# Reordering the first loads of a fused layer's middle pipeline on eight Trainium2 cores

## The chip, the cores and the metric

The kernel runs on the 8 cores of one Trainium2 chip, each core on its own batch row of 2048 tokens. The metric is the device time in microseconds of the slowest core. The cores do not wait for one another in the part that is changed.

## The reference, cut to what matters

Two post-norm layers are computed on x of shape (8, 2048, 1024). Layer 0 is a gated delta-rule attention followed by a ternary linear map on Hadamard-rotated, 4-bit quantised activations; layer 1 is a local attention and a quantised gated MLP.

```python
o = o * rsqrt(mean(o * o, -1) + 1e-5) * o_norm_w * silu(gate)   # per head, 16 heads of 128
x = layernorm(x + (o.reshape(B, T, 2048) @ o_proj_w.T) @ out_proj_w.T)
xq = quantize_activations(x @ H)                 # H: 1024 x 1024 Hadamard
x = layernorm(x + einsum('bsi,oi->bso', xq, ternary(weight)))
q, k, v = x @ Wq + bq, x @ Wk + bk, x @ Wv + bv  # then local attention
x = layernorm(x + local_attention(q, k, v))
x = layernorm(x + bitlinear(silu(bitlinear(x, w_gate)) * bitlinear(x, w_up), w_down))
```

## The kernel before, in words

The program is a sequence of stages. The first projects and scans layer 0's attention and leaves the heads' outputs and gates in HBM. The middle pipeline, the stage with the names that begin in `mb_`, takes these to the inputs of layer 1's attention. The last stage does the attention and the MLP. On core 0 the middle pipeline begins at about 993.6 us of the profiled execution and its last blocks overlap the last stage near 1490 to 1530 us.

The middle pipeline works on 16 blocks of 128 tokens (NT = 16). For block a the vector engine normalises and gates the outputs (`on_sb`, product called "o2"), SyncE's queue transposes them by a DMA transpose into `oT_sb`, and TensorE multiplies by `opw_sb` ("OP", L1632), then, after ScalarE's copy `y_sb` (L1769 and L1776), by `outw_sb` ("OU", L1624). After a layernorm come the Hadamard product with `hpm_sb` ("H"), quantisation, the ternary weights `tern_sb` ("F"), the scaling by the row `fsc_sb` (L1924), another layernorm, the value weights `wv_sb` ("V") with the bias row `bvb_sb` (L1906), and the product with `wa_sb` ("T"). In iteration s the engines take block s-1 through OP and OU, block s-2 through H and F, and block s-3 through V and T; each engine's order is written out by hand.

Besides, the pipeline turns layer 1's MLP weights into ternary fp8, in 96 pieces of 512 KB through five buffers `wr_sb`: GpSimd's queue loads a piece, GpSimd scales it (L1514), ScalarE takes the sign (L1738, two pieces at each of three places of an iteration, the first of them before the copy `y_sb`), and GpSimd's queue stores it.

At the head, before block 0, TensorE makes 16 products "A" of query and key weights (L1598) that the vector engine and ScalarE copy into `wa_sb` in turn (L1831, L1841, L1745), then short bias products (L1607). The vector engine waits for `ld_small` ahead of L1834, between the first and the second four of its copies; `ld_small` counts four loads: two of `bqk_sb`, `bvb_sb` and `fsc_sb`. It scales `opw_sb` in place (L1844) after its last copy. GpSimd's queue issues `opw_sb`, four pieces of `wr_sb` (1 to 4), `outw_sb`, `hpm_sb` and `wv_sb`, and, once the bias products are done, piece 0. SyncE's queue issues the rows of block 0 (`on_sb`, `gl_sb`), the four small loads, the residual `r_sb` of block 0, then the transpose of block 0, the transpose of `tern_sb`, and only then the rows of block 1.

Of the kernel before, what the change touches and what calls it, by code (L numbers as in the profile page):

```python
# [121 lines left out]
def program(T, tables):  # L122
# [27 lines left out]
    d_bv1 = dram_in("bv1", (1, 1024))  # L150
# [25 lines left out]
    s_fq = scr("s_fq", (1024, 1024))  # L176
    s_fsc = scr("s_fsc", (1, 8, 128), F32)
    s_v1 = scr("s_v1", (128, NT, 1024))
    s_wop = scr("s_wop", (128, 16 * 1024))
    s_wout = scr("s_wout", (128, 8 * 1024))  # L180
# [10 lines left out]
    def sig(name, step=1):  # L191
        sigs.append(Sig(es.enter_context(nc.semaphore(name)), tables.setdefault(name, {}), step))
        return sigs[-1]
# [92 lines left out]
    st_fq = [sig(f"ffw_stored{i}", 16) for i in range(2)]  # L286
    st_fsc = sig("fsc_stored", 16)
# [413 lines left out]
    ld_tern = sig("tern_moved", 16)  # L701
# [757 lines left out]
    st_q1 = (sig("t_stored0", 16), sig("t_stored1", 16))  # L1459
    st_v1 = (sig("v1_stored0", 16), sig("v1_stored1", 16))  # L1460
    ld_small = sig("small2_loaded", 16)
    ldwr = [sig(f"wr_loaded{i}", 16) for i in range(NWR)]
    stw8 = [sig(f"w8_stored{i}", 16) for i in range(NW8)]

# [28 lines left out]
    def mb_pool(G):  # L1493
        ac, pe = AC["mb"], PE["mb"]
        scan_over(G)
        G.wait_ge(*stwb.end())
        G.dma_start(out=opw_t, in_=s_wop).then_inc(*wmb["op"].done())

        def load(i):
            G.dma_start(out=wr_t[i % NWR], in_=W_SRC[W_TERN[i][0]][:, wcols(i)]).then_inc(*ldwr[i % NWR].done(i))  # L1500

        for i in range(1, NWR):
            load(i)
        G.dma_start(out=outw_t, in_=s_wout).then_inc(*wmb["out"].done())
        G.dma_start(out=hpm_t, in_=d_hpm[:, :]).then_inc(*wmb["hpm"].done())
        G.dma_start(out=wv_t, in_=s_wv1).then_inc(*wmb["v1"].done())
        G.wait_ge(*PE["mb"]("uc"))
        load(0)
        G.wait_ge(*VE["mb"]("winv"))
        for i in range(len(W_TERN) + 2):  # L1510
            if i < len(W_TERN):
                w = W_TERN[i][0]
                G.wait_ge(*ldwr[i % NWR](i))
                G.tensor_scalar(wr_t[i % NWR], wr_t[i % NWR], thr_t[:, w:w + 1], M23, OP.mult,  # L1514
                                OP.add).then_inc(*POOL.done("wy", i))
            j = i - 2
            if j >= 0:
                G.wait_ge(*ac("w8", j))
                G.dma_start(out=W_DST[W_TERN[j][0]][:, wcols(j)],
                            in_=w8_t[j % NW8]).then_inc(*stw8[j % NW8].done(j))  # L1520
                if j + NWR < len(W_TERN):
                    load(j + NWR)

    def mb_sync(Y):
        pe, ve, ac = PE["mb"], VE["mb"], AC["mb"]
        scan_over(Y)

        def load_row(c):
            b = c % 2
            if c >= 2:  # L1530
                Y.wait_ge(*ld_oT[b](c - 2))
            Y.dma_start(out=on_t[b], in_=s_o[:, c, :, :]).then_inc(*ldo[b].done(c))
            if c >= 2:
                Y.wait_ge(*ve("o2", c - 2))
            Y.dma_start(out=gl_t[b], in_=s_gate[:, c, :]).then_inc(*ldg[b].done(c))

        def load_res(c):
            if c >= 2:
                Y.wait_ge(*ve("x2", c - 2))
            Y.dma_start(out=r2_t[c % 2], in_=xtok[c * CC:(c + 1) * CC, :]).then_inc(*ldr[c % 2].done(c))  # L1540

        load_row(0)
        Y.dma_start(out=bqk_t[:, 0:8], in_=d_bq1).then_inc(*ld_small.done())
        Y.dma_start(out=bqk_t[:, 8:16], in_=d_bk1).then_inc(*ld_small.done())
        Y.dma_start(out=bvb_t, in_=d_bv1.partition_broadcast(128)).then_inc(*ld_small.done())
        Y.wait_ge(*st_fsc.end())
        Y.dma_start(out=fsc_t, in_=s_fsc.rearrange("a i p -> a (i p)").partition_broadcast(128)).then_inc(*ld_small.done())
        load_res(0)
        for s in range(NT + 4):
            c, d = s - 4, s - 3  # L1550
            if 0 <= c < NT:
                Y.wait_ge(*ve("ts", c))
                Y.dma_start(out=s_q1[:, c, :, :], in_=ts_t).then_inc(*st_q1[c % 2].done(c))
            if 0 <= d < NT:
                Y.wait_ge(*ve("x3", d))
                if 1 <= d < NT - 2:
                    Y.wait_ge(*pe("T", d - 1))
                    Y.wait_ge(*st_x3f[(d - 1) % 2](d - 1))
                if d < NT - 2:
                    Y.dma_start_transpose(out=x3f_t.rearrange("p (k t) -> p k t", k=8),  # L1560
                                          in_=x3_t).then_inc(*ld_x3f[d % 2].done(d))
                Y.dma_start(out=s_x3[:, d, :], in_=x3_t).then_inc(*st_x3[d % 2].done(d))
            if s < NT:
                Y.wait_ge(*ve("o2", s))
                if s >= 2:
                    Y.wait_ge(*pe("OP", s - 2, 1))
                Y.dma_start_transpose(out=oT_t[s % 2].rearrange("p (k t) -> p k t", k=16),  # L1567
                                      in_=on_t[s % 2]).then_inc(*ld_oT[s % 2].done(s))
                if s == 0:
                    for i in range(2):  # L1570
                        Y.wait_ge(*st_fq[i].end())
                    Y.dma_start_transpose(out=tern_t.rearrange("p (k o) -> p k o", k=8),
                                          in_=s_fq).then_inc(*ld_tern.done())
            if s + 1 < NT:
                load_row(s + 1)
            if 0 <= d < NT:
                Y.wait_ge(*(ac("x3f", d) if d >= NT - 2 else ld_x3f[d % 2](d)))
                Y.dma_start(out=s_x3f[:, d, :, :], in_=x3f_t).then_inc(*st_x3f[d % 2].done(d))
                Y.wait_ge(*ve("vs", d))
                Y.dma_start(out=s_v1[:, d, :], in_=vs_t).then_inc(*st_v1[d % 2].done(d))  # L1580
            if s + 1 < NT:
                load_res(s + 1)
            if s == NT:
                first_loads(Y)
            if s == NT + 1:
                second_loads(Y)
# [203 lines left out]
    def mb_vector(V):  # L1790
# [63 lines left out]
        for s in range(1, NT + 4):  # L1854
# [56 lines left out]
            if 0 <= a < NT:  # L1911
# [6 lines left out]
                if a >= 2:  # L1918
                    V.wait_ge(*pe("X2", a - 2))
                V.tensor_scalar(x2_t[a % 2], r2_t[a % 2], mv2_t[:, 0:1], rs2_t,  # L1920
                                OP.subtract, OP.mult).then_inc(*ve.done("x2", a))
            if 0 <= b < NT:
                V.wait_ge(*pe("F", b, 1))
                V.scalar_tensor_tensor(r3_t, banks[:, 6 * 512:8 * 512], hq_t[:, 6 + b % 2:7 + b % 2],  # L1924
                                       fsc_t, OP.mult, OP.mult).then_inc(*ve.done("u3", b))
                V.wait_ge(*ve.last())
                V.tensor_tensor(r3_t, r3_t, x2_t[b % 2], OP.add).then_inc(*ve.done())
                ln_stats(V, ve, r3_t, st_t[1], mv3_t, ("ln3", b))
# [666 lines left out]
```

## Time and profile before

| | us |
|---|---|
| median of three runs | 2285.3 (2272.93 to 2287.28) |
| the profiled execution, device time | 2281.48 |
| its span, slowest core (core 0) | 2279.9 |
| spans of cores 1 to 7 | 2267.3, 2251.7, 2263.9, 2258.3, 2240.5, 2269.0, 2255.6 |
| TensorE busy in the span of core 0 | 1950.5 (86%) |
| VectorE, ScalarE, GpSimd busy | 1429.4, 1171.8, 512.2 |

The span is from the first to the last instruction of the core; 1.6 us of the device time lie around it. Busy shares are means over stages with different limits. All rows are of core 0 unless they are said to be another core's, and times in them count from the start of the span. q0 is the DMA queue that GpSimd issues to, q1 the one that SyncE issues to.

### The profile page before, as it was taken

What the parts mean: (1) busy time and instruction counts of PE and PEld (TensorE: products, weight loads), DVE (VectorE), ACT (ScalarE), POOL (GpSimd) and SP (SyncE); (2) the same over time, 40 slices, a digit from 0 to 9 for tenths busy, and PEclk for the clock granted to TensorE, in tenths of its full rate; (3) what the DMA queues carried; (4) which work ended last, traced back from release to release, by engine and by line L of the source; (5) the groups of instructions that cost most, each with busy time, mean ns of one, the idle gap of its engine ahead of it and who ended that gap; (6) DMA issues with size and microseconds to landing.
All of it is one profiled execution on the core that took longest, in us unless ns stands there. A gap on an engine that the chain in (4) does not pass through costs nothing.

```text
span 2279.9 us, 55710 instructions; the slowest of 8 cores (2240.5 to 2279.9 us)
## 1 busy us (share of the span) xinstructions
PE 1950.5 (86%) x21064; PEld 1129.4 (50%) x21064; DVE 1429.4 (63%) x1978; ACT 1171.8 (51%) x1731; POOL 512.2 (22%) x508
## 2 busy tenths in 40 slices
PE   5899967777777777664899999979999999999998
PEld 4444325545554554533566666644444444444443
DVE  3699885657666666623677777655655565556553
ACT  5688967567765766522444445414333333333331
POOL 0012004343333433312554555510000000000000
PEclk8899979789888888876999999999999999999999
DMA  6798637565656655599899998793113111221121
GB/s 179 181 221 178 135 104 206 153 176 160 190 145 164 185 143 169 133 241 255 261 259 267 262 270 261 240 273 105 47 47 83 57 47 47 79 61 47 38 47 47
DMA packets 285155, 351.23 MB, mean 154 GB/s; under 512 B 205872, under 2 KB 207280, under 8 KB 277728
## 3 DMA queue, kind: packets, MB, share of 16 engines
q1 hardware_dynamic: 251840, 218.49, 34.6%
q0 software_dynamic: 33056, 129.17, 21.5%
q8 instruction: 176, 2.88, 0.5%
q14 instruction: 83, 0.68, 0.1%
HBM read 265.02 MB, written 86.32 MB: 154 GB/s over the span
## 4 chain that ended last, share of the span: by engine, by line
PE 47%; DVE 22%; issue 14%; ACT 10%; DMA 3%; SPq 3%; POOL 1%; DVEq 1%; ACTq 0%; POOLq 0%
PE banks L2204 13%; PE banks L2217 10%; DVE cv_sb L575 7%; PE banks L1036 6%; PE banks L1624 3%; PE banks L1006 2%; SPq L1567 2%; DVE vo_sb L1797 2%; PE banks L1002 1%; PE banks L1105 1%; PE banks L2142 1%; ACT osq_sb L1722 1%; DMA xt_sb<-xtok 1%; ACT pre_sb L475 1%; PE banks L1053 1%
## 5 line engine op out<-in xcount | busy, mean ns | idle before, releaser
L2293 ACT ACTIVATE g_sb<-banks,xs_sb 128x512 bf16<-128x512 f32 x128 | 87.9, 687 | 328.0 <-PE banks L2204 307.1
L2204 PE MATMUL banks<-tg_sb,xqT_sb 128*128 128x512 fp8e4 x1024 | 242.1, 379 | 0.0
L2204 PE MATMUL banks<-tu_sb,xqT_sb 128*128 128x512 fp8e4 x1024 | 241.9, 379 | 0.0
L575 DVE SCALAR_TENSOR_TENSOR cv_sb<-pre_sb,convs_sb,cv_sb 128x2048 f32<-128x2048 f32 x96 | 226.5, 2359 | 19.6 <-ACT cv_sb L487 10.3
L2217 PE MATMUL banks<-td_sb,hT_sb 128*128 128x512 fp8e4 x1024 | 225.7, 379 | 0.0
L2413 DVE SCALAR_TENSOR_TENSOR h_sb<-banks,xs_sb,g_sb 128x512 bf16<-128x512 f32 x128 | 95.9, 750 | 133.1 <-ACT g_sb L2293 70.3
L1036 PE MATMUL banks<-gw_sb,xnb_sb 128*128 128x512 bf16 x512 | 154.7, 463 | 18.5 <-issue 9.1
L2204 PEld LDWEIGHTS banks<-tu_sb,xqT_sb 128*128 128x128 bf16 x1024 | 100.2, 98 | 120.8
L2217 PEld LDWEIGHTS banks<-td_sb,hT_sb 128*128 128x128 bf16 x1024 | 99.6, 98 | 117.5
L2204 PEld LDWEIGHTS banks<-tg_sb,xqT_sb 128*128 128x128 bf16 x1024 | 98.4, 98 | 114.0 <-issue 0.4
L1514 POOL TENSOR_SCALAR wr_sb<-wr_sb,thr_sb 128x1024 f32<-128x1024 f32 x96 | 119.7, 1248 | 87.1 <-DMA wr_sb<-wg 37.3
L1632 PE MATMUL banks<-oT_sb,opw_sb 128*128 128x128 bf16 x2048 | 122.4, 222 | 14.1 <-DMA oT_sb<-on_sb 14.1
L1632 PEld LDWEIGHTS banks<-oT_sb,opw_sb 128*128 128x128 bf16 x2048 | 119.3, 99 | 17.7 <-issue 14.1
L414 PE MATMUL banks<-xnf_sb,vw_sb 128*128 128x512 bf16 x512 | 113.9, 383 | 8.5 <-ACT pre_sb L475 8.5
L1299 DVE TENSOR_TENSOR mp_sb<-mp_sb,banks 128x256 bf16<-128x256 bf16 x192 | 71.2, 416 | 69.7 <-ACT mp_sb L1214 69.2
L1209 ACT ACTIVATE nl_sb<-banks 128x512 bf16<-128x512 f32 x160 | 101.7, 636 | 25.3 <-PE banks L1002 24.6
L1036 PEld LDWEIGHTS banks<-gw_sb,xnb_sb 128*128 128x128 bf16 x512 | 54.2, 113 | 100.9 <-issue 68.6
L2318 ACT ACTIVATE hy_sb<-h_sb,xs_sb 128x1024 f32<-128x1024 bf16 x64 | 68.3, 1137 | 68.4 <-DVE hm_sb L2429 67.5
L1738 ACT ACTIVATE w_sb<-wr_sb 128x1024 fp8e4<-128x1024 f32 x96 | 97.5, 1052 | 6.9 <-POOL wr_sb L1514 5.7
L915 POOL TENSOR_TENSOR sd_sb<-s_sb,lamC_sb 128x1024 f32<-128x1024 bf16 x31 | 58.8, 1896 | 168.9 <-DVE s_sb L1330 168.9
L2095 POOL DMA_DIRECT2D y<-y0out_sb x8 | 4.3, 536 | 407.2 <-DVE sm_sb L2350 371.1
L414 PEld LDWEIGHTS banks<-xnf_sb,vw_sb 128*128 128x128 bf16 x512 | 49.7, 98 | 72.5 <-issue 15.6
(283 smaller groups left out, 3958.4 us busy)
## 6 DMA issues: line engine op xcount, KB each, us to landing
wf_sb<-wg SPq DMA_DIRECT2D x16, 1024.0 KB, 7.6
wf_sb<-wu SPq DMA_DIRECT2D x16, 1024.0 KB, 6.6
wf_sb<-wd SPq DMA_DIRECT2D x16, 1024.0 KB, 5.9
wr_sb<-wg POOLq DMA_DIRECT2D x32, 512.0 KB, 9.0
wr_sb<-wu POOLq DMA_DIRECT2D x32, 512.0 KB, 8.9
wr_sb<-wd POOLq DMA_DIRECT2D x32, 512.0 KB, 6.7
xt_sb<-xtok SPq DMA_DIRECT2D x16, 512.0 KB, 4.4
xt_sb<-ffw POOLq DMA_DIRECT2D x16, 512.0 KB, 5.4
```

Of the source, the lines that this page charges most:

```text
L414: mm = T_.matmul(pb[4 * (jj % 2) + n], qkvw_t[w][:, o:o + 128], xv[:, 4 * n:4 * n + 4, k, :], start=(k == 0), stop=(k == NCH - 1))
L575: V.scalar_tensor_tensor(cv, pre[:, i:i + T], convs_t[:, jj * 4 + i:jj * 4 + i + 1], cv, OP.mult, OP.add).then_inc(*ve.done("cv", jj))
L1036: mm = T_.matmul(bank("G", a, n), xnb_t[a % 2][:, hs(k, 128)], gw_t[:, o:o + 512], start=(k == 0), stop=(k == NCH - 1))
L1209: S.activation(nl_t[n % 2][:, hs(u, 512)], bank(*f), AF.Copy).then_inc(*ac.done("out", *f))
L1299: V.tensor_tensor(p_cols(n, u, j), p_cols(n - 1, u, j), bank(*f).rearrange("p (g w t) -> p g w t", g=4, w=2)[:, :, 1, :], OP.add).then_inc ...
L1514: G.tensor_scalar(wr_t[i % NWR], wr_t[i % NWR], thr_t[:, w:w + 1], M23, OP.mult, OP.add).then_inc(*POOL.done("wy", i))
L1632: mm = T_.matmul(pb[bank][:, jj * 128:(jj + 1) * 128], w[:, o:o + 128], xT[:, k * 128:(k + 1) * 128], start=(k == 0), stop=(k == nk - 1))
L1738: S.activation(w8_t[i % NW8], wr_t[i % NWR], AF.Sign, bias=-M23, saturate=False).then_inc(*ac.done("w8", i))
L2204: mm = T_.matmul(pb[bank], xqT_t[c % 2][:, k * 128:(k + 1) * 128], wt, start=(k == 0), stop=(k == NCH - 1))
L2217: mm = T_.matmul(pb[4 + half], hT_of(c)[:, k * 128:(k + 1) * 128], td_t[:, o:o + 512], start=(k == 0), stop=(k == 31))
L2293: S.activation(g_t[n % 2], pb[n % 2], AF.Silu, scale=xs_t[s % 2][:, 3:4]).then_inc(*ac.done("gs", s, n))
L2413: V.scalar_tensor_tensor(h, pb[2 + n % 2], xs_t[c % 2][:, 4:5], g_t[n % 2], OP.mult, OP.mult).then_inc(*ve.done("h", c, n))
```

## The change

In `mb_pool` the load of `outw_sb` moves ahead of the four pieces of `wr_sb`. Behind it GpSimd waits for the arrival of block 0's transposed outputs; `wr_sb` 1 to 4, `hpm_sb` and `wv_sb` are issued behind that wait. In `mb_sync` the loads of `bvb_sb` and `fsc_sb` leave the head and come behind the transpose of `tern_sb`; the residual and the rows of block 1 are issued right behind the transpose of block 0, ahead of `tern_sb`. `bvb_sb` and `fsc_sb` count on a semaphore of their own, `ld_rows`, for which the vector engine waits ahead of block 0's scaling (L1924 of before); `ld_small` now counts the two `bqk_sb` loads.

```diff
+    ld_rows = sig("rows_loaded", 16)
...
+        G.dma_start(out=outw_t, in_=s_wout).then_inc(*wmb["out"].done())
+        G.wait_ge(*ld_oT[0](0))
         for i in range(1, NWR):
             load(i)
-        G.dma_start(out=outw_t, in_=s_wout).then_inc(*wmb["out"].done())
         G.dma_start(out=hpm_t, in_=d_hpm[:, :]).then_inc(*wmb["hpm"].done())
         G.dma_start(out=wv_t, in_=s_wv1).then_inc(*wmb["v1"].done())
         G.wait_ge(*PE["mb"]("uc"))
...
         Y.dma_start(out=bqk_t[:, 8:16], in_=d_bk1).then_inc(*ld_small.done())
-        Y.dma_start(out=bvb_t, in_=d_bv1.partition_broadcast(128)).then_inc(*ld_small.done())
-        Y.wait_ge(*st_fsc.end())
-        Y.dma_start(out=fsc_t, in_=s_fsc.rearrange("a i p -> a (i p)").partition_broadcast(128)).then_inc(*ld_small.done())
-        load_res(0)
         for s in range(NT + 4):
...
                 if s == 0:
-                    for i in range(2):
-                        Y.wait_ge(*st_fq[i].end())
-                    Y.dma_start_transpose(out=tern_t.rearrange("p (k o) -> p k o", k=8),
-                                          in_=s_fq).then_inc(*ld_tern.done())
+                    load_res(0)
             if s + 1 < NT:
                 load_row(s + 1)
+            if s == 0:
+                for i in range(2):
+                    Y.wait_ge(*st_fq[i].end())
+                Y.dma_start_transpose(out=tern_t.rearrange("p (k o) -> p k o", k=8),
+                                      in_=s_fq).then_inc(*ld_tern.done())
+                Y.wait_ge(*st_fsc.end())
+                Y.dma_start(out=fsc_t, in_=s_fsc.rearrange("a i p -> a (i p)").partition_broadcast(128)).then_inc(*ld_rows.done())
+                Y.dma_start(out=bvb_t, in_=d_bv1.partition_broadcast(128)).then_inc(*ld_rows.done())
...
             if 0 <= b < NT:
+                if b == 0:
+                    V.wait_ge(*ld_rows.end())
                 V.wait_ge(*pe("F", b, 1))
```

## Rows read from the trace of the kernel before

**Rows 1.** Chain that ended last, 960 to 1200 us: start, us, what
```profile
1009.38 33.81 SPq L1567
1043.36 9.21 SPq L1572
1052.62 4.79 DMA on_sb<-s_o
...
1069.16 3.60 SPq L1567
```

**Rows 2.** Waits, 980 to 1130 us: total us, times, longest
```profile
ACT osq_sb L1722 <- DMA on_sb<-s_o: 39.3, 3, 26.6
...
PE banks L1624 <- ACT y_sb L1769: 9.5, 1, 9.5
```

**Rows 3.** Timeline of the head: start, us, instructions [idle before <-releaser]
```profile
996.83 0.56 POOL L1504 DMA_DIRECT2D outw_sb<-s_wout  x1
...
1010.05 13.97 PE L1598 MATMUL banks<-wkT_sb,wqT_sb 128*128 128x512 bf16 x64 [1.07 <-DVE wa_sb L1831]
...
1025.47 0.18 DVE L1834 CAST b_sb<-bqk_sb 128x16 bf16<-128x16 f32 x1 [13.77 <-DMA fsc_sb<-s_fsc]
...
1026.81 3.48 PE L1598 MATMUL banks<-wkT_sb,wqT_sb 128*128 128x512 bf16 x8 [2.79 <-DVE wa_sb L1841]
...
1028.37 4.61 DVE L1844 TENSOR_SCALAR opw_sb<-opw_sb,onw_sb 128x8192 bf16<-128x8192 bf16 x2
...
1030.12 1.74 PE L1607 MATMUL banks<-b_sb,wkT_sb 128*128 128x2 bf16 x64
...
1046.12 3.30 POOL L1514 TENSOR_SCALAR wr_sb<-wr_sb,thr_sb 128x1024 f32<-128x1024 f32 x3 [11.27 <-DMA wr_sb<-wg]
...
1047.85 8.57 PE L1632 MATMUL banks<-oT_sb,opw_sb 128*128 128x128 bf16 x128 [14.08 <-DMA oT_sb<-on_sb]
...
1063.30 2.00 ACT L1738 ACTIVATE w_sb<-wr_sb 128x1024 fp8e4<-128x1024 f32 x2
...
1065.21 0.58 ACT L1769 ACTIVATE y_sb<-banks 128x512 bf16<-128x512 f32 x1
...
1101.87 1.28 DVE L1924 SCALAR_TENSOR_TENSOR r_sb<-banks,hq_sb,fsc_sb 128x1024 f32<-128x1024 f32 x1
```

**Rows 4.** DMA issues, 994 to 1000 us: KB each, median us to landing
```profile
opw_sb<-s_wop POOLq DMA_DIRECT2D x1, 4096.0 KB, 18.8
wr_sb<-wg POOLq DMA_DIRECT2D x4, 512.0 KB, 26.2
outw_sb<-s_wout POOLq DMA_DIRECT2D x1, 2048.0 KB, 37.0
wv_sb<-s_wv POOLq DMA_DIRECT2D x1, 2048.0 KB, 46.7
hpm_sb<-hpm POOLq DMA_DIRECT2D x1, 1024.0 KB, 42.2
...
r_sb<-xtok SPq DMA_DIRECT2D x1, 512.0 KB, 31.7
```

**Rows 5.** DMA queues, 1034 to 1037 us: packets, MB, share of 16 engines
```profile
q0 software_dynamic: 68, 0.56, 103.2%
q1 hardware_dynamic: 68, 0.02, 4.3%
```

**Rows 6.** DMA queues, 1047.8 to 1052.6 us
```profile
q1 hardware_dynamic: 5427, 1.39, 127.2%
```

**Rows 7.** DMA queues, 1043 to 1045 us
```profile
q0 software_dynamic: 143, 0.57, 80.2%
```

**Rows 8.** Timeline, SyncE's queue: core 5's first and last transpose, core 0's last
```profile
977.61 32.18 SPq L1567 DMA_TRANSPOSE oT_sb<-on_sb  x1
...
1416.70 4.74 SPq L1567 DMA_TRANSPOSE oT_sb<-on_sb  x1
...
1450.71 4.80 SPq L1567 DMA_TRANSPOSE oT_sb<-on_sb  x1
```

## The prediction, made before the changed kernel ran

> **What bounds the kernel now.** I read the page first for the span and the stages: TensorE is busy for 86% of it, but that is a mean, and the change touches only the first 60 us of the middle pipeline. So next the chain of waits of that stretch [rows 1]. It shows SyncE's queue held for 33.8 us by the transpose of block 0, then for 9.2 us by that of the ternary weights, and only then the rows of block 1. Last the timeline and the waits of the stretch, for what each engine stood at [rows 2, 3]. TensorE idles 14.1 us for block 0's transposed outputs and 9.5 us for the copy `y_sb`. That copy is not late through TensorE, which was done with both OP products at 1056.4 (1047.85 + 8.57). It stands on ScalarE behind the squares of block 1 and two signs, and ScalarE waited 26.6 us for block 1's rows. Here the chain runs through SyncE's queue to ScalarE.
>
> Why the transpose is slow is read from packets. From 1034 to 1037 us each queue moved 68 packets, one for one: q0's of 8 KB (0.56 MB in 68), the transpose's of 256 bytes [rows 5]. Alone, q1 moved 5427 of these in 4.8 us, 1131 per us [rows 6]. The outputs of a block are 512 KB, so 2048 packets: 1.8 us alone, and next to nothing while q0 has large packets. It landed just before TensorE's start at 1047.85 [rows 3], 38 us after its issue. The last load of q0's head, `wv_sb`, landed at about 1044.6 [rows 3, 4], 3 us earlier. **The transpose ends when q0 has drained**, whatever its own size.
>
> **Part 1: the transpose of block 0.** Landings of q0 before, from the issue of `outw_sb` at 996.83, with `hpm_sb` and `wv_sb` 0.5 us apart behind it [rows 3, 4]: `opw_sb` about 1013.0, `outw_sb` 1033.8, `hpm_sb` 1039.6, `wv_sb` 1044.6. After the change only `opw_sb` and `outw_sb` lie ahead. `outw_sb` is as large as `wv_sb`, which took 5.0 us behind `hpm_sb`; with its four predecessors of `wr_sb` it took up to 20.8. I take 5.5 us, as nothing is left between: landing at 1018.5, and the transpose 3 us later at 1021.5 (bounds 1021 to 1027, the latter with 11 us for `outw_sb`). The residual, which landed at 1028.7 ahead of the transpose on q1 [rows 4], no longer precedes it.
>
> **Part 2: the vector engine's wait.** It stood 13.8 us for `fsc_sb` to 1025.47 [rows 3]. The two `bqk_sb` loads alone can't be later than q0's drain, so it is released by 1018.5. TensorE's 64 "A" matmuls end at 1024.0, and the last eight follow without the 2.8 us wait, at 0.22 us each as in that group and not 0.43: 1025.8. The bias products add 3.6 us (twice 1.74 and a short one), so 1029.4; `opw_sb` is scaled by 1029.4 too (4.61 us behind the last copy at 1024.7). With the bias copy, **OP of block 0 starts at 1030.7, not 1047.85**: 17 us. The transpose has 9 us to spare there. OP ends at 1039.3.
>
> **Part 3: the copy y_sb, where I expect the gain to be cut.** ScalarE's first two signs come ahead of it, and they need piece 0 of `wr_sb`, which is issued last of all on q0. Before, it landed at 1046.1, when GpSimd began [rows 3], and nobody felt it. Now the five pieces, `hpm_sb` and `wv_sb` (5.5 MB) start once the transpose has landed. The wait costs GpSimd nothing else: behind it are these issues alone, since its arithmetic needs piece 0 anyway. With 2.5 us from landing to first packet q0 restarts at 1024; that lead is an estimate from block 1's rows, which landed 4.8 us from issue with about 2 us of data (bounds 1023 to 1029) [rows 1]. Four pieces are 512 packets of 4 KB, which q0 moves at 143 in 2 us beside a transpose [rows 7]: 7.2 us. `hpm_sb` 5.8 and `wv_sb` 5.0 as before, piece 0 1.8. Block 1's rows and the residual (1.5 MB, 384 packets of 4 KB) are issued from 1020 and about 1 MB is through by then; the remaining 0.5 MB (128 packets) takes its time from q0, at the same rate 1.8 us more. Sum 21.6 us: **piece 0 lands at 1045.6, as before**. The first scaling is 1.1 us and the two signs 2.0 [rows 3], with a wait for the second scaling between them and handovers some 3.5 to 4.8 in all; I take 1050.4 against 1065.21, **14.8 us earlier**. Block 1's rows, landed near 1028, and its squares and root (till 1036 behind the scaling of `opw_sb`) are earlier than that.
>
> **Part 4: SyncE's queue.** The moved instructions are one residual, two row loads (issue about 0.4 us each), `fsc_sb` and `bvb_sb` (about 1.4 us together). They go past the 2 MB transpose of the ternary weights, 8192 packets. It is issued near 1022 and gets one packet for each of q0's 896; the other 7300 take 6.5 us after 1046 [rows 6], so it lands near 1052.5. The issue ends some us ahead of that, as block 0's ended at 1043.2 and TensorE had the data at 1047.8; I take 1049. With the two rows behind it, the transpose of block 1, whose product is ready at 1040, is issued at 1050.5 instead of 1069.16: 18.6 us earlier, more than the 14.8, so the queue isn't last. The new wait for `ld_rows` holds the vector engine only if the rows land after 1101.87 - 14.8 = 1087 [rows 3]; they land near 1057. The ternary weights are due a few us before that and have some 25 us.
>
> The one rule that could make this bandwidth sum wrong is a ceiling. The trace has `wv_sb`'s 2 MB in 5.0 us, 400 GB/s, while `hpm_sb` took 5.8 us for 1 MB. The Trainium skill, "DMA: Bandwidth & Descriptors", section "Where 436 GB/s comes from", puts the HBM side at about 358 GB/s per core; by that (an estimate from the page) the 5.8 MB ahead of piece 0 take 16 us and not 21.6, and the gain is 20 us. The short stretch above 358 doesn't agree with it as a limit.
>
> **Does it last?** Behind the head each block depends on the one before, and nothing is tied to a fixed time. Core 5 issued its first transpose 31.8 us before core 0 (977.61 against 1009.38), its last 34.0 us before [rows 8], and ended 39.4 us before. A shift at the head comes through whole. So 2281.48 - 14.8 = 2266.7 for the profiled execution; the median of the runs lies 3.8 above it, and 2285.3 - 14.8 = **2270.5 us**.
>
> **The rivals.** (a) *Fast drain*: the restarted q0 moves all at the 400 GB/s of `wv_sb`: 5.8 MB in 14.5 us, piece 0 at 1038.5, copy at 1043, gain 22, 2263 us. For it: `wv_sb`; against: `hpm_sb` at 5.8 us per MB, and the pieces at 0.57 MB in 2 us [rows 7]. More than 26 us can't come, as the OP product ends at 1039.3. (b) *Gain given back*: q0 restarts at 1029, with all of it at `hpm_sb`'s 5.8 us per MB: that would be over 30 us, copy near 1060 or later, gain 5 or less; or the stores and pieces of the next signs meet the ternary transpose and block 1 loses what block 0 won. 2280 us. (c) *The ternary transpose starves, slower*: block 0's transpose had q1 to itself from 1028.7 to 1047.5, 18.8 us for 2048 packets [rows 3, 4]. If that is its price beside q0 in every case, four times as many take 75 us from 1022, SyncE's queue is free at 1097, block 1's transpose comes at 1098, 29 us late against 1069.16 [rows 1], and the time is 2314 us. It decides from 1069 on. Against it: 5427 packets in 4.8 us once q0 is empty, and q0 is empty by 1046. The Trainium skill, same page, section "Queues, rings and completion order", says that an engine alternates between queues packet by packet; the 68 to 68 agree, and by it the forecast stands, not 2314. (d) *Nothing changes* because the transpose is slow in itself: then gain 0, 2285; the packets speak against it, and I count it with (b).
>
> **How the numbers follow.** Forecast (gain 10 to 20) 0.62; (a) 0.12; (b) with (d) 0.20; (c) 0.06. The range reaches from a gain of 29, which takes in (a) and the spread of runs (2273 to 2287), to a gain of 1: 2256 to 2284, leaving out (c) and a part of (b). About 1%, 23 us, is what a measurement of this kernel tells from no change, so faster begins at 2262.4: half of (a) and a twelfth of the forecast, 0.12. Slower is (c), 0.06. The rest, 0.82, is within 1%.
>
> **What would show it.** The first transpose on SyncE's queue drops from 33.8 us to about 12, landing near 1022. The vector engine's wait names `bqk_sb` and ends 7 us earlier. OP of block 0 starts about 17 us earlier in the stage, TensorE then idles some 11 us for `y_sb`, and ScalarE's wait ahead of the first sign names GpSimd and piece 0. The ternary transpose's issue takes some 27 us. Stage times are to be counted from the stage's start. I am wrong if piece 0 lands well off the 52 us behind the stage's start, if the second transpose comes later than 75 us behind it, or if the blocks that follow widen their spacing.

## The result, and the profile after

The changed kernel takes 2291.9 us, the kernel before 2277.3 us (medians of all 21 runs each). The ratio of the compared runs is 1.0056, 95% interval 1.0037 to 1.0075. **It is slower by 0.6%, some 13 us, where 15 us less were forecast.** The ratios leave disturbed executions out, in which one die or both run at a lower clock; run e10 below had one undisturbed execution in four (2299.7 us, not the profiled one), so it has no ratio.

First the page of the changed kernel, whose profiled execution took 2282.98 us (slowest: core 5): span, chain by line, and the two groups that grew.

```profile
span 2281.4 us, 55712 instructions; the slowest of 8 cores (2251.2 to 2281.4 us)
...
PE banks L2209 13%; PE banks L2222 10%; DVE cv_sb L575 7%; PE banks L1036 6%; PE banks L1627 4%; DMA wr_sb<-wg 2%; PE banks L1006 2%; DVE vo_sb L1800 2%; PE banks L1002 1%; DMA xt_sb<-xtok 1%; PE banks L1105 1%; PE banks L1635 1%; PE banks L2147 1%; ACT pre_sb L475 1%; ACT osq_sb L1725 1%
...
L1516 POOL TENSOR_SCALAR wr_sb<-wr_sb,thr_sb 128x1024 f32<-128x1024 f32 x96 | 120.2, 1252 | 94.6 <-DMA wr_sb<-wg 61.9
L1741 ACT ACTIVATE w_sb<-wr_sb 128x1024 fp8e4<-128x1024 f32 x96 | 97.9, 1053 | 52.3 <-POOL wr_sb L1516 46.3
```

The same two groups before:

```profile
L1514 POOL TENSOR_SCALAR wr_sb<-wr_sb,thr_sb 128x1024 f32<-128x1024 f32 x96 | 119.7, 1248 | 87.1 <-DMA wr_sb<-wg 37.3
L1738 ACT ACTIVATE w_sb<-wr_sb 128x1024 fp8e4<-128x1024 f32 x96 | 97.5, 1052 | 6.9 <-POOL wr_sb L1514 5.7
```

A DMA has entered the list of the chain, `wr_sb<-wg`, the pieces of the weights. ScalarE now waits 46.3 us for GpSimd, where it was 5.7, and GpSimd 61.9 us for pieces of `wg`, where it was 37.3.

The timeline of the head on core 5 answers to [rows 3] and to the transposes of [rows 1]. The stage starts at 984.7 (TensorE's first product of it).

```profile
1000.51 7.59 SPq L1565 DMA_TRANSPOSE oT_sb<-on_sb  x1
...
1008.58 0.18 DVE L1837 CAST b_sb<-bqk_sb 128x16 bf16<-128x16 f32 x1 [5.76 <-DMA bqk_sb<-bk]
...
1009.79 57.75 SPq L1574 DMA_TRANSPOSE tern_sb<-s_fq  x1
...
1010.71 2.09 POOL L1501 DMA_DIRECT2D wr_sb<-wg  x4 [24.44 <-DMA oT_sb<-on_sb]
...
1022.47 8.93 PE L1635 MATMUL banks<-oT_sb,opw_sb 128*128 128x128 bf16 x128 [0.51 <-DVE bb_sb L1851]
...
1064.80 3.30 POOL L1516 TENSOR_SCALAR wr_sb<-wr_sb,thr_sb 128x1024 f32<-128x1024 f32 x3 [41.74 <-DMA wr_sb<-wg]
...
1068.07 0.58 ACT L1772 ACTIVATE y_sb<-banks 128x512 bf16<-128x512 f32 x1
...
1069.20 11.51 SPq L1565 DMA_TRANSPOSE oT_sb<-on_sb  x1
```

The first transpose is short, the vector engine is released early, and block 0's product waits no more for the transposed outputs. All that was gained is then waited away: piece 0 lands 80 us behind the stage's start, and the copy `y_sb` follows it. In the same time SyncE's queue is held for 57.8 us by the ternary transpose.

The DMA queues of the changed kernel, core 5, in three stretches of 3 us (packets, MB, share of 16 engines). First 1021 to 1024 us, which answers to [rows 5]:

```profile
q0 software_dynamic: 166, 0.70, 95.0%
q1 hardware_dynamic: 180, 0.05, 14.3%
```

Then 1057 to 1060 us, still both queues:

```profile
q1 hardware_dynamic: 99, 0.03, 161.1%
q0 software_dynamic: 6, 0.07, 6.4%
```

And 1066 to 1069 us, the ternary transpose alone, which answers to [rows 6]:

```profile
q1 hardware_dynamic: 3287, 0.83, 122.8%
```

In the first the queues alternate, as before, and 14.3% of 16 engines for 3 us over 180 packets is 38 ns a packet. In the second hardly anything moves, 0.10 MB in 3 us: 161% over 99 packets is 0.8 us a packet (a share above 100% means that packets of one engine overlap in time). Alone, 123% over 3287 packets is 18 ns. A packet of this transpose can take forty times as long while q0 still has work, and q0 moved 6 packets in these 3 us, against 166 in the first stretch. The counts, 99 to 6, no longer match one for one, so turn-taking alone doesn't describe this stretch.

One core can't stand for all here, as the cores differ. The table has means over the 8 cores of each profiled execution, in us behind the stage's start (TensorE's product with `wsum_sb`), from the timelines: the start of block 0's product, of GpSimd's first scaling (piece 0), of the copy `y_sb`; the issue time of the ternary transpose; for block 1's transpose start and length; and the starts of block 2's and block 15's. e4, e7 and e11 were executed once, and their time stands in place of a ratio; their positions are comparable, their times can't be told from noise.

| kernel | OP | piece 0 | y_sb | ternary issue | block 1 at, length | block 2 at | block 15 at | ratio (interval) |
|---|---|---|---|---|---|---|---|---|
| before | 54.2 | 52.5 | 72.3 | 10.2 | 76.3, 4.1 | 99.6 | 455.6 | 1 |
| changed | 36.8 | 68.2 | 71.5 | 46.1 | 73.2, 11.9 | 104.6 | 460.2 | 1.0056 (1.0037 to 1.0075) |
| e1 GpSimd's edit alone | 37.9 | 72.0 | 80.3 | 26.6 | 80.6, 4.6 | 106.6 | 460.8 | 1.0064 (1.0035 to 1.0092) |
| e2 SyncE's edits alone | 49.9 | 49.2 | 59.9 | 14.8 | 63.9, 13.3 | 96.9 | 452.2 | 0.9964 (0.9936 to 0.9993) |
| e3 ternary waits | 36.1 | 52.9 | 56.2 | 11.7 | 67.1, 15.8 | 101.3 | 456.4 | 1.0010 (0.9960 to 1.0061) |
| e4 plain load | 36.5 | 63.4 | 66.7 | 0.4 | 45.3, 23.4 | 92.6 | 448.0 | 2270.4 us |
| e5 ternary behind block 1 | 36.6 | 43.5 | 48.3 | 42.8 | 45.8, 11.6 | 103.6 | 465.8 | 1.0047 (1.0024 to 1.0071) |
| e6 GpSimd waits for ternary | 36.2 | 71.3 | 74.6 | 13.3 | 45.0, 22.9 | 100.2 | 455.7 | 1.0012 (0.9980 to 1.0043) |
| e7 plain, 256 bytes | 36.5 | 54.3 | 57.5 | 32.7 | 61.3, 14.0 | 98.2 | 453.4 | 2286.7 us |
| e8 e2, rows later | 49.9 | 49.2 | 59.7 | 14.3 | 63.7, 5.8 | 90.4 | 445.9 | 0.9962 (0.9935 to 0.9990) |
| e9 e3, rows later | 36.3 | 52.9 | 56.1 | 9.3 | 62.9, 11.4 | 95.6 | 453.2 | 0.9973 (0.9949 to 0.9997) |
| e11 e5, four transposes | 36.4 | 43.6 | 48.0 | 36.7 | 45.8, 11.8 | 99.1 | 460.6 | 2278.1 us |
| e12 changed, rows later | 36.1 | 72.3 | 75.6 | 50.2 | 76.4, 5.7 | 106.0 | 461.0 | 1.0070 (1.0040 to 1.0101) |

In the changed kernel OP comes 17 us earlier and block 15 comes 4.6 us later, the cores' mean. The metric takes the slowest core, and the head has become uneven: the ternary issue takes 38.4 to 57.8 us by core, piece 0 lands at 59.9 to 80.1 (before: 51.2 to 54.7), block 15 comes at 453.0 to 468.8 (before: 452.1 to 459.1). The latest core is 9.7 us later. Of the two profiled executions alone this can't be made a time: their longest spans, 2281.4 and 2279.9 us, differ by 1.5, since the two cores enter the stage at different times (984.7 and 993.7 us). But 16 compared executions of the changed kernel and 55 of the kernel before have the spans of all cores on record: the cores' mean is 2267.5 against 2261.9 us, the slowest core 2287.4 against 2276.5 on the mean, so 5.6 and 10.9 us. The spread between cores is about half of the loss.

### The profile page after: what moved, and what is told of

The parts are those of the page before. It is cut to its first block, busy times and chain, and to the rows that moved or that the text cites. A ratio compares the mean times of both kernels' runs of the same rounds, so it can differ in the third digit from the quotient of the medians.

```text
span 2281.4 us, 55712 instructions; the slowest of 8 cores (2251.2 to 2281.4 us)
## 1 busy us (share of the span) xinstructions
PE 1944.2 (85%) x21064; PEld 1125.4 (49%) x21064; DVE 1424.7 (62%) x1978; ACT 1173.3 (51%) x1731; POOL 514.9 (23%) x508
## 3 DMA queue, kind: packets, MB, share of 16 engines
q1 hardware_dynamic: 251840, 218.49, 36.1%
## 4 chain that ended last, share of the span: by engine, by line
PE 49%; DVE 22%; issue 13%; ACT 10%; DMA 4%; DVEq 1%; POOL 1%; SPq 0%; ACTq 0%; POOLq 0%
PE banks L2209 13%; PE banks L2222 10%; DVE cv_sb L575 7%; PE banks L1036 6%; PE banks L1627 4%; DMA wr_sb<-wg 2%; PE banks L1006 2%; DVE vo_sb L1800 2%; PE banks L1002 1%; DMA xt_sb<-xtok 1%; PE banks L1105 1%; PE banks L1635 1%; PE banks L2147 1%; ACT pre_sb L475 1%; ACT osq_sb L1725 1%
## 5 line engine op out<-in xcount | busy, mean ns | idle before, releaser
L1516 POOL TENSOR_SCALAR wr_sb<-wr_sb,thr_sb 128x1024 f32<-128x1024 f32 x96 | 120.2, 1252 | 94.6 <-DMA wr_sb<-wg 61.9
L1741 ACT ACTIVATE w_sb<-wr_sb 128x1024 fp8e4<-128x1024 f32 x96 | 97.9, 1053 | 52.3 <-POOL wr_sb L1516 46.3
L1209 ACT ACTIVATE nl_sb<-banks 128x512 bf16<-128x512 f32 x160 | 100.2, 626 | 26.4 <-PE banks L1002 25.4
L2323 ACT ACTIVATE hy_sb<-h_sb,xs_sb 128x1024 f32<-128x1024 bf16 x64 | 68.3, 1137 | 68.0 <-DVE hm_sb L2434 67.1
L1036 PEld LDWEIGHTS banks<-gw_sb,xnb_sb 128*128 128x128 bf16 x512 | 54.7, 114 | 96.2 <-issue 65.3
L1627 PE MATMUL banks<-outw_sb,y_sb 128*128 128x512 bf16 x256 | 62.2, 399 | 37.4 <-ACT y_sb L1772 37.4
```

Of the source, the lines that this page charges most:

```text
L1036: mm = T_.matmul(bank("G", a, n), xnb_t[a % 2][:, hs(k, 128)], gw_t[:, o:o + 512], start=(k == 0), stop=(k == NCH - 1))
L1209: S.activation(nl_t[n % 2][:, hs(u, 512)], bank(*f), AF.Copy).then_inc(*ac.done("out", *f))
L1627: mm = T_.matmul(pb[bank], xT[:, k * 128:(k + 1) * 128], w[:, o:o + 512], start=(k == 0), stop=(k == NCH - 1))
L1741: S.activation(w8_t[i % NW8], wr_t[i % NWR], AF.Sign, bias=-M23, saturate=False).then_inc(*ac.done("w8", i))
```

## The experiments

**Theory 1**: the ternary transpose, in flight beside q0's loads, slows itself and them. **Theory 2**: the moved loads on SyncE's queue are what costs. The first two runs split the change.

**e1**: the lines of `mb_pool` alone, `mb_sync` as before.

> The edit of GpSimd's queue alone (outw_sb first, the pieces, hpm_sb and wv_sb behind block 0's transposed outputs); SyncE's queue as before, so bvb_sb, fsc_sb and the residual still precede the first transpose, and the ternary transpose still follows it directly. Theory 1 (a ternary transpose in flight beside q0's bulk loads slows both): the ternary transpose is again issued beside the restarted q0, so its issue takes 35 us or more and piece 0 lands 60 us or later behind the stage's start; block 1's rows come behind it, so block 1's transpose is later than before's 76 us, near 85 to 95, and the time is above that of the kernel before by 10 us or more. Theory 2 (the loss comes from the residual, block 1's rows and the bias rows moved on SyncE's queue): the ternary issue stays near 25 us, piece 0 lands near 52 and the time is no worse than before.

Timeline of e1, its slowest core 7 (stage start 999.1):

```profile
1029.70 44.72 SPq L1573 DMA_TRANSPOSE tern_sb<-s_fq  x1
...
1077.34 3.30 POOL L1515 TENSOR_SCALAR wr_sb<-wr_sb,thr_sb 128x1024 f32<-128x1024 f32 x3 [38.65 <-DMA wr_sb<-wg]
```

**e2**: the lines of `mb_sync`, the semaphore and the vector engine's wait alone; `mb_pool` as before.

> The edits of SyncE's queue and the semaphore alone; GpSimd's queue as before, with no wait. Theory 1 (overlap of the ternary transpose with q0's loads costs): block 0's transpose drains with q0 as before (some 30 us of issue), after which q0 holds only piece 0, so the ternary transpose takes about 10 us, piece 0 lands near 52, the copy y_sb comes 60 to 65 us behind the stage's start instead of 72 as block 1's rows are no longer behind the ternary transpose, and the time falls by 5 to 10 us. Theory 2 (SyncE's new order costs by itself): block 1's transpose, behind three small loads, lands later than before and the time rises by 5 us or more.

Timeline of e2, core 0 (stage start 991.5):

```profile
1007.02 28.00 SPq L1564 DMA_TRANSPOSE oT_sb<-on_sb  x1
...
1036.99 13.82 SPq L1573 DMA_TRANSPOSE tern_sb<-s_fq  x1
...
1053.89 13.23 SPq L1564 DMA_TRANSPOSE oT_sb<-on_sb  x1
```

GpSimd's edit by itself makes the kernel as slow as the whole change, SyncE's by itself makes it faster. In e1 the ternary issue is long on five cores (30.6 to 44.7 us) and 8 to 10 us on three, where it was through about when q0 restarted; the copy is late on all but two. The mean of 26.6 us misses the 35 or more that were expected, and part of the lateness has another cause: with the residual, `bvb_sb` and `fsc_sb` still ahead of it, block 0's transpose lands at 34.2 us instead of 25.8, and q0 restarts 8 us later. On the two cores where the ternary weights landed soonest, at 45.4 and 47.8 us, piece 0 still came at 64.5 and 69.1. In e2 the first transpose drains with q0 in 28 us, the ternary one meets piece 0 alone and takes 14, and the copy comes 12 us earlier. But block 1's transpose takes 13.3 us in place of 4.1: theory 2 holds for a part.

**e3**: the changed kernel, and the ternary transpose waits until q0 is empty.

```diff
                     Y.wait_ge(*st_fq[i].end())
+                Y.wait_ge(*ldwr[0](0))
                 Y.dma_start_transpose(out=tern_t.rearrange("p (k o) -> p k o", k=8),
...
```

> The changed kernel, with one more wait: SyncE issues the ternary transpose only once piece 0 of the weights, the last of q0's head, has landed. Theory 1: q0's 5.5 MB then drain as the blind sum had it, piece 0 lands at 48 to 54 us behind the stage's start instead of 68 on the mean of the cores, the ternary issue takes about 10 us, the copy y_sb comes at about 56, and the time falls below the kernel before by 8 to 15 us. Rival (q0 restarts slowly, or is slowed by the other cores and not by the transpose): piece 0 stays at 60 or later, and the time is not below that of before.

Timeline of e3, core 3 (stage start 992.2), then its q0 from 1034.2 to 1037.2 us:

```profile
1045.31 8.02 SPq L1575 DMA_TRANSPOSE tern_sb<-s_fq  x1
...
1045.42 3.30 POOL L1516 TENSOR_SCALAR wr_sb<-wr_sb,thr_sb 128x1024 f32<-128x1024 f32 x3 [16.80 <-DMA wr_sb<-wg]
...
1054.98 18.75 SPq L1565 DMA_TRANSPOSE oT_sb<-on_sb  x1
```

```profile
q0 software_dynamic: 93, 1.00, 103.1%
```

With the transpose away piece 0 lands at 52.9, on every core between 51.4 and 54.1, and the copy comes at 56.2, 16 us before that of before. This removes theory 1's rival. And yet the time is that of before, so I missed the time: block 1's transpose ends at 82.9 (67.1 + 15.8), 2.5 us later than before, and block 2's follows it. The issue time understates the ternary transpose here: its data land 21.5 us from issue, with the steady pieces beside it, against 13.3 us before.

**e4 and e7**: what of the ternary transfer does it? In e4 a plain load brings the same 2 MB, in e7 eight plain loads bring it in pieces of 256 bytes.

```diff
-                Y.dma_start_transpose(out=tern_t.rearrange("p (k o) -> p k o", k=8),
-                                      in_=s_fq).then_inc(*ld_tern.done())
+                Y.dma_start(out=tern_t.rearrange("p (k o) -> p k o", k=8),                     # e4
+                            in_=s_fq.rearrange("(k p) o -> p k o", p=128)).then_inc(*ld_tern.done())
+                for k in range(8):                                                             # e7
+                    Y.dma_start(out=tern_t.rearrange("p (c k q) -> p c k q", k=8, q=128)[:, :, k, :],
+                                in_=s_fq[k * 128:(k + 1) * 128, :].rearrange("p (c q) -> p c q", q=128)).then_inc(*ld_tern.done())
```

> The changed kernel with the ternary transpose replaced by a plain load of the same 2 MB (the ternary weights are then not transposed, so the ternary product is computed on other data). Theory 1a (it is the transpose, not the bytes): both queues run at 250 GB/s or more, 7.5 MB in 30 us, piece 0 lands at 50 to 56 us behind the stage's start and the load of the weights takes under 35 us. Rival (2 MB more in flight beside 5.5 MB is what costs, whatever its kind): piece 0 lands at 60 us or later.

> The changed kernel with the ternary transpose replaced by eight plain loads of the same 2 MB in pieces of 256 bytes (the blocks are then not transposed within themselves, so the ternary product is computed on other data): as many descriptors of that size as the transpose, without transposing. Theory A (alternation by packet: many small packets beside few large ones): piece 0 lands like with the transpose, 60 us or later, the small loads starve until q0 has drained, but both queues together keep over 150 GB/s throughout. Theory B (the transpose itself holds the engines, which the profile shows as 20 to 60 GB/s from 51 to 63 us of the transposing run): without it piece 0 lands by 56.

The queues of e4, core 6, 1028.2 to 1031.2 us, 36 to 39 us behind the stage's start:

```profile
q0 software_dynamic: 116, 0.42, 62.2%
q1 hardware_dynamic: 116, 0.24, 29.7%
```

Those of e7, core 6, 1043.9 to 1046.9 us, 42 to 45 us behind it:

```profile
q0 software_dynamic: 83, 0.77, 94.2%
q1 hardware_dynamic: 86, 0.02, 4.9%
```

e7 decides it for q0: packets of the transpose's size cost q0 almost nothing (piece 0 at 54.3 against 52.9 with none), and all eight cores lie between 53.2 and 55.2. From 30 to 54 us behind the start the two queues move 281 to 294 GB/s on the mean by core, and never less than 173 in any 3 us, where the changed kernel has 33 in the stretch shown above. (The 20 to 60 GB/s that the expectation puts at "51 to 63 us" are those of core 5 from 1051 to 1063, 66 to 79 us behind its stage's start.) So neither the number nor the size of the packets does it, but **that this transfer transposes**.

Theory A was right in its other half: e7's small packets also wait for q0, turn for turn, and its eight loads hold SyncE's queue for 32.7 us. Of the changed kernel's 46.1 us, this much comes without any transposing. e4 missed its 50 to 56, and its stretch has 220 GB/s, not 250 or more: large packets of q1 take their turns too, and cost q0 10 us, steadily (61.3 to 65.6 by core). Still e4's block 2 comes at 92.6, since SyncE's queue is held 0.4 us and block 1's transpose starts at 45.3.

The table lets one see what sets block 2's transpose. Means of the table: end of block 1's issue to block 2's start is 19.2 us before, 19.5 in the changed kernel, 19.7 in e2, 18.4 in e3; where that end is early (e4, 68.7), block 2 comes 25.9 us behind the copy, as it does in e1 (26.3). Two routes, **the copy plus 26 us and block 1's transpose end plus 19.5 us, and the later one counts**. In the changed kernel that is the second: block 1's transpose starts 3.1 us earlier than before and takes 7.8 us longer. The rule is read off means. Within 2 us on the mean it also fits e6, e8 and e9, but in e7 and e12 block 2 comes 3.4 and 4.4 us later than it gives, on one core of e12 by 10.9; what acts there isn't settled.

**e5** tries to shorten both: the ternary transpose and the two rows behind block 1's transpose, the former waiting for `wv_sb`, piece 0 ahead of `hpm_sb`.

```diff
-            if s == 0:
+            if s == 1:
                 for i in range(2):
                     Y.wait_ge(*st_fq[i].end())
+                Y.wait_ge(*wmb["v1"].end())
...
+        G.wait_ge(*PE["mb"]("uc"))
+        load(0)
         G.dma_start(out=hpm_t, in_=d_hpm[:, :]).then_inc(*wmb["hpm"].done())
         G.dma_start(out=wv_t, in_=s_wv1).then_inc(*wmb["v1"].done())
-        G.wait_ge(*PE["mb"]("uc"))
-        load(0)
```

> The changed kernel with the ternary transpose and the two rows fsc_sb and bvb_sb one block later, behind the transpose of block 1 and the load of block 2's rows, the transpose waiting for wv_sb; and with piece 0 ahead of hpm_sb and wv_sb on q0. Theory (two routes set block 2's transpose: the copy y_sb plus some 26 us, and the end of block 1's transpose issue plus some 19.5 us): piece 0 lands near 44 us behind the stage's start, the copy comes near 48 or at the end of block 0's product, block 1's transpose ends near 56 as q0 drains near 52, so block 2's transpose is issued at 76 to 82 instead of 100, and the shift lasts: 14 to 24 us faster than before. Rival (the steady spacing gives the gain back, or only one of the routes is real): block 2's transpose at 90 or later, or the last block's less than 10 us earlier than before's 456 us; time within 8 us of before.

Timeline of e5, its slowest core 0 (stage start 999.7):

```profile
1044.38 12.34 SPq L1565 DMA_TRANSPOSE oT_sb<-on_sb  x1
...
1058.02 38.36 SPq L1575 DMA_TRANSPOSE tern_sb<-s_fq  x1
...
1070.82 1.11 POOL L1516 TENSOR_SCALAR wr_sb<-wr_sb,thr_sb 128x1024 f32<-128x1024 f32 x1 [17.77 <-DMA wr_sb<-wg]
```

The copy came at 48.3 and block 1's transpose ended at 57.4, as worked out; the time, forecast 14 to 24 us below that of before, is 0.5% above it. q0's bulk had landed, but the ternary transpose now ran beside the steady loads and stores of the pieces, and with only those beside it on its core it took 37.3 to 49.9 us. It holds SyncE's queue, and block 2's transpose waits behind it: TensorE on core 0 waits 19.4 us for block 2's transposed outputs, and 21.4 us for `x_sb`, which comes late through ScalarE, held 25.5 us by stores of pieces. For the ternary weights themselves it waits 3.9 us. **e11** cuts it in four on the same queue.

```diff
-                Y.dma_start_transpose(out=tern_t.rearrange("p (k o) -> p k o", k=8),
-                                      in_=s_fq).then_inc(*ld_tern.done())
+                for q in range(4):
+                    Y.dma_start_transpose(out=tern_t[:, q * 2048:(q + 1) * 2048].rearrange("p (k o) -> p k o", k=2),
+                                          in_=s_fq[:, q * 256:(q + 1) * 256]).then_inc(*ld_tern.done())
```

> The kernel with the ternary transpose behind block 1's, as four transposes of 512 KB one behind the other instead of one of 2 MB. Theory 1 (a transpose from HBM beside q0's pieces goes at a few packets per us, however it is cut): the four take 35 to 50 us together, as the one took 42.8 on the mean. Rival (a single long transpose is what stalls; one of 512 KB beside the pieces takes 5 to 13 us as block 1's and 2's do): together 20 to 30 us, and block 2's transpose before 92 us behind the stage's start.

Timeline of e11, core 7:

```profile
1047.79 32.82 SPq L1576 DMA_TRANSPOSE tern_sb<-s_fq  x4
```

36.7 us on the mean, 25.1 to 47.5 by core: cutting doesn't cure it, if it helps at all.

**e6**: GpSimd waits for the ternary transpose in place of block 0's outputs, `G.wait_ge(*ld_tern.end())` for `G.wait_ge(*ld_oT[0](0))`.

> The changed kernel, but GpSimd's wait is for the ternary transpose and no longer for block 0's outputs, so that no bulk load of q0 runs beside it. Theory 1: the ternary issue takes 8 to 12 us, ends near 34 us behind the stage's start; q0 restarts near 38, and piece 0 lands near 60; block 1's transpose is issued near 46 beside the pieces and ends when q0 has drained, near 60; the copy is at 63. Block 2's transpose near 90 by the copy's route, so 6 to 12 us faster than before. Rival (the ternary transpose is slow in the head whatever q0 does): its issue takes 30 us or more, and the time is above that of the changed kernel.

Timeline of e6, core 0 (stage start 991.4):

```profile
1017.84 12.36 SPq L1574 DMA_TRANSPOSE tern_sb<-s_fq  x1
...
1034.34 2.09 POOL L1501 DMA_DIRECT2D wr_sb<-wg  x4 [41.39 <-DMA tern_sb<-s_fq]
...
1036.44 22.39 SPq L1565 DMA_TRANSPOSE oT_sb<-on_sb  x1
...
1062.17 3.31 POOL L1516 TENSOR_SCALAR wr_sb<-wr_sb,thr_sb 128x1024 f32<-128x1024 f32 x3 [24.17 <-DMA wr_sb<-wg]
```

The ternary transpose is short again, without any wait of its own; the rival falls. But q0 restarts 43 us into the stage, where 38 was expected, piece 0 lands at 71.3 instead of 60, and the copy route leaves none of the 6 to 12 us expected: 74.6 + 26 = 100.6, measured 100.2.

e6 also shows that not every transpose does this. Block 1's, 512 KB from SBUF (`on_sb`), runs here beside all of q0's bulk. The queues of core 0, 1045 to 1048 us:

```profile
q0 software_dynamic: 222, 0.79, 104.0%
q1 hardware_dynamic: 222, 0.06, 8.4%
```

Turn for turn, 18 ns a packet, and 281 GB/s. From q0's restart to piece 0 it is 28.8 us on the mean (42.5 to 71.3), against 26.6 in e3 with no transpose beside it and 42.4 in the changed kernel (each from the landing that q0 waits for).

**e8, e9, e10 and e12** move `fsc_sb` and `bvb_sb` behind block 1's transpose: e8 in e2, e9 in e3, e10 and e12 (one kernel) in the changed kernel.

```diff
                                       in_=s_fq).then_inc(*ld_tern.done())
+            if s == 1:
                 Y.wait_ge(*st_fsc.end())
                 Y.dma_start(out=fsc_t, in_=s_fsc.rearrange("a i p -> a (i p)").partition_broadcast(128)).then_inc(*ld_rows.done())
```

> The edits of SyncE's queue alone (as in the run of that name), with fsc_sb and bvb_sb moved further, behind block 1's transpose. Theory (block 1's transpose took 13.3 us there because the two rows, 1 MB, lie ahead of it on q1): it takes 5 to 9 us, with the residual alone ahead of it, ends near 70 us behind the stage's start instead of 77, block 2's transpose comes at 88 to 91 instead of 97, and the time is 10 to 14 us below that of before, 5 or more below the edits of SyncE's queue alone. Rival (GpSimd's pieces beside it are what slows block 1's transpose): it stays at 11 us or more and the time at that of the edits of SyncE's queue alone.

> The changed kernel with both repairs: the ternary transpose waits for piece 0, and fsc_sb and bvb_sb come behind block 1's transpose. Theory (block 2's transpose is issued at the later of the copy y_sb plus 26 us and the end of block 1's transpose issue plus 19.5 us): the copy at 56 as with the wait alone, block 1's transpose issued at 64 to 67, 6 us long instead of 15.8, so block 2's at 90 to 93 instead of 101, and the last one near 446; 8 to 12 us faster than before. Rival (the rows are not what holds block 1's transpose here): it stays over 11 us long, and the time is that of before.

> The changed kernel with fsc_sb and bvb_sb behind block 1's transpose, nothing else. It apportions the loss. Theory: the ternary transpose still runs beside q0's loads (issue near 46 us on the mean, 38 to 58 by core), the copy stays near 71 to 72, but block 1's transpose is some 6 us long instead of 11.9, so block 2's is issued near 98 to 99, as before's 99.6: time within 4 us of before, 6 below the changed kernel. Rival (the rows cost nothing there): block 2's at 104 as in the changed kernel, and the time as slow.

> The kernel of the run e10 again, as that one's executions were disturbed. Theory: the ternary issue near 45 us, the copy near 70, block 1's transpose some 7 us long against 11.9 in the changed kernel, block 2's issued at 98 to 102, the last one near 456 to 458; time at that of before or up to 0.4% above, some 4 us below the changed kernel on the mean of the cores. Rival: nothing gained over the changed kernel, the last transpose at 460 or later.

Timeline of e8, core 7 (stage start 982.4), then of e12, core 2 (989.3):

```profile
1030.04 14.04 SPq L1573 DMA_TRANSPOSE tern_sb<-s_fq  x1
...
1046.71 8.17 SPq L1564 DMA_TRANSPOSE oT_sb<-on_sb  x1
```

```profile
1014.91 65.14 SPq L1574 DMA_TRANSPOSE tern_sb<-s_fq  x1
...
1077.48 3.31 POOL L1516 TENSOR_SCALAR wr_sb<-wr_sb,thr_sb 128x1024 f32<-128x1024 f32 x3 [51.66 <-DMA wr_sb<-wg]
...
1080.78 3.90 SPq L1565 DMA_TRANSPOSE oT_sb<-on_sb  x1
```

In e8 block 1's transpose takes 5.8 us and not 13.3, block 2 comes at 90.4, block 15 9.7 us before that of before; the time is 0.4%, some 9 us, below it, where 10 to 14 were expected. Against e2 the ratio shows no step, though the positions do (6.3 us at block 15). e9 was half right: 11.4 us for block 1's transpose where 6 was expected and e8 has 5.8, and 0.3% where 8 to 12 us were expected. The landings say why. In e8 the ternary weights have landed (62.6 us behind the start) when block 1's transpose is issued (63.7). In e9 they land at 72.7, with block 1's transpose issued at 62.9 behind them on the same queue, and on every core its issue ends 1.0 to 3.2 us after that landing. On core 3 of e9 (stage start 977.6):

```profile
1028.80 8.21 SPq L1575 DMA_TRANSPOSE tern_sb<-s_fq  x1
...
1037.72 13.81 SPq L1565 DMA_TRANSPOSE oT_sb<-on_sb  x1
```

The first landed 21.6 us from its issue, at 1050.4, and the second ended at 1051.5. In e12 the transpose is 5.7 us as expected, the rows' 6 us are back, and the kernel is as slow as ever: the ternary issue took 33.9 to 69.9 us by core, block 2 came at 87.0 on the luckiest core and at 123.5 on the unluckiest, and the slowest counts. My expectation of the time missed. The queues of the luckiest core 5, 1020 to 1048 us, then q1 of the unluckiest core 1, 1014 to 1078 us, in both cases while the ternary transpose ran:

```profile
q0 software_dynamic: 993, 5.71, 73.9%
q1 hardware_dynamic: 6308, 1.61, 35.5%
```

```profile
q1 hardware_dynamic: 5977, 1.53, 85.6%
```

That is 25 ns a packet on the one, beside all of q0's bulk, and 147 ns on the other. So being beside q0 doesn't always slow this transpose: on core 5 its issue of 33.9 us is about what turn-taking alone takes in e7 (32.7). In e10, the same kernel, the positions in the head were like e12's (ternary 44.3, block 1's transpose 7.1 us, block 2 at 102.9).

Of the versions run, e2, e8 and e9 are faster than the kernel before, by 0.3 to 0.4%, with interval ends of 0.9990 to 0.9997 next to 1.

## Why the prediction was wrong, step by step

**Reading the bound: right.** Block 0's transpose was held by q0's bulk, and ended 9.7 us from issue once that was gone. It landed 25.5 us behind the stage's start on core 5; 27.9 was forecast (1021.5 - 993.6).

**Part 1 and 2: right.** OP was forecast 37 us behind the start, and measured at 36.8. The vector engine's wait names `bqk_sb`, 5.8 us.

**Part 3: the failed step.** The sum for q0's drain (21.6 us, piece 0 at 52) comes near what e3 and e7 measure, 52.9 and 54.3. It was helped by luck: in e3 the landing that q0 waits for came 1.6 us earlier than forecast (26.3, not 27.9), and lead and drain took 2.5 us more (26.6, not 24.1). Wrong was its term for what lies beside: I gave the ternary transpose a turn for a turn at no cost. Beside it piece 0 came at 68.2. I had only seen turns: 68 to 68 packets in one stretch of another transpose [rows 5]. A count of packets can't tell how long each takes.

The Trainium skill, "DMA: Bandwidth & Descriptors", section "Queues, rings and completion order", has the alternation by packet, and 180 to 166 from 1021 to 1024 us agrees with it. From 1057 to 1060 us, at 99 to 6, it doesn't. The rule tells who goes next; what decided here is how long a packet takes, 18 ns or 0.8 us. Its section "Rules for kernel authors" says, next to a warning of corrupted data, that a transpose next to ordinary DMAs needs nothing. In time it was not free here: piece 0 came at 68.2 us with the ternary transpose beside q0, at 52.9 without (e3).

**Part 4: failed too.** Forecast was an issue of 27 us for the ternary transpose; measured 46.1. The turns were sized 6 us too short (32.7 in e7), and some 13 us are the slow packets. Block 1's transpose was to start at 57 behind the stage's start (1050.5 - 993.6) and started at 73.2. The 1 MB of rows ahead of it was priced at its issue time alone; in q1 it lies ahead of the transpose's packets: 11.9 us long against 4.1, and 5.7 without the rows (e12).

**"Does it last": right, and it carried the loss.** From block 2's transpose to block 15's are 356.0 us before, 355.6 in the changed kernel, 355.3 and 355.5 in e2 and e8. It doesn't hold everywhere: in e5 and e11, with the ternary transpose in the steady part, they are 362.2 and 361.5.

**The rivals.** (c) had the sign and the place, a ternary transpose that starves beside q0 and frees SyncE's queue too late, with 0.06. Its price of 75 us came near on the worst core (57.8; 69.9 in e12). I dismissed it because q0 would be empty by 1046; but q0's emptying was itself held up. (b)'s second half, block 1 losing what block 0 won, is the rest of it. The range left (c) out on the strength of a rate read with q0 empty [rows 6]. The 0.82 for a time within 1% of before did come true, but by luck: it was given for a gain of about 15 us, and a loss of 13 falls in the same band.

**The slowest core.** The mean of the cores lost 4.6 us at block 15, the latest core 9.7, and over the recorded spans 5.6 and 10.9. A mechanism with a spread costs the metric its upper end; the prediction reckoned with one core.

**Left open**: why a transposing packet slows so, on some cores and only from some point on (on core 5 of the changed kernel 38 ns from 1021 to 1024, 0.8 us from 1057 to 1060). Size is not it by itself: e11's four of 512 KB take 9.2 us each beside the pieces, together nearly as long as the one of 2 MB (36.7 against 42.8). The source differs too, HBM for the ternary weights and SBUF for the blocks' outputs, but no run separates it: block 1's transpose has 18 ns a packet beside q0's bulk in e6, and 69 ns in e11 (core 0, 1039 to 1042 us, 117.5% of 16 engines over 819 packets). That the other cores' traffic plays a part is possible and wasn't tried.

## What to carry to other kernels

Before a load is moved next to a DMA transpose, look for a stretch in which such a transpose and such loads are in flight together, and read the time per packet, not only the count. A wait that lifts traffic off one transfer puts it beside the next one on the queue: name that one, and keep a large transpose for a time when the other queue is empty. And when a head has two routes, end both in the sum: here the copy came 16 us earlier (e3) for nothing.

## What the hardware showed that I had not expected

- A 2 MB DMA transpose from HBM takes 8 to 17 us of issue with the other queue nearly empty (e3, e6, before), and 33.9 to 69.9 us beside its loads (e12); the steady stream of 512 KB pieces is enough (37.3 to 49.9 us, e5). In the changed kernel both queues of core 5 together fell to 0.10 MB in 3 us.
- Not every transpose beside q0's loads does this: block 1's, 512 KB from SBUF, had 18 ns a packet, turn for turn, and q0 needed 28.8 us from its restart to piece 0 (e6), against 26.6 with no transpose beside it (e3).
- As many bytes in plain packets of 256 bytes cost the other queue 1.4 us but held their own queue for 32.7 (e7); in packets of 2 KB they cost it 10.5 us (e4).
- The same program's cores differed by 36 us in that one issue (e12), with no wait between them.
